# First layer norm folded into the feature projection, last plans set between quads

## What was changed

The matrix `centre` (the identity less 1/128 everywhere) is multiplied once with the 128x129 weights, which takes the mean out of each of their columns. The transposes then read x itself as it was loaded, the features are made with the centred weights, and the division by the deviation is the scale of the copy of the features out of PSUM, graph by graph, four copies in place of two. The four normalising copies of a batch on ScalarE are gone. Apart from this, the last three plans, which stood one behind the other after the last batch, are each put behind one of units 16, 17 and 18.

```diff
--- before.py
+++ after.py
@@ -100,10 +100,11 @@
         x_all = sb("x_all", [P, B, D])
 
         mask = sb("mask", [P, 2, G, N])
-        xn = sb("xn", [P, 2, G, D])
+        centre = sb("centre", [P, P])
+        w_centred = sb("w_centred", [P, D + 1])
         RING = 3
         adj_ring = sb("adj_ring", [P, RING, G, N])
-        xnT = sb("xnT", [P, G, N])
+        xT_here = sb("xT_here", [P, G, N])
         h_sb = sb("h_sb", [P, 2, G, D + 1])
         attT = sb("attT", [P, G, N])
         att = sb("att", [P, G, N])
@@ -206,12 +207,13 @@
         made, ident_made, tables_made, bias_done, bias_copied = (
             sem("made"), sem("ident_made"), sem("tables_made"), sem("bias_done"), sem("bias_copied"))
         pad_step, spare_out, pad_made, pads_out = sem("pad_step"), sem("spare_out"), sem("pad_made"), sem("pads_out")
-        a_summed, wT_done, wT_copied, ws_done, ws_copied = (
-            sem("a_summed"), sem("wT_done"), sem("wT_copied"), sem("ws_done"), sem("ws_copied"))
+        a_summed, wT_done, wT_copied, ws_done, ws_copied, wc_done, wc_copied, centre_made = (
+            sem("a_summed"), sem("wT_done"), sem("wT_copied"), sem("ws_done"), sem("ws_copied"),
+            sem("wc_done"), sem("wc_copied"), sem("centre_made"))
         w_high, w_low = sem("w_high"), sem("w_low")
         stats_made, mv_made, stats2_made, mv2_made = sem("stats_made"), sem("mv_made"), sem("stats2_made"), sem("mv2_made")
         log_made, guess_made, newton_step, back_made = sem("log_made"), sem("guess_made"), sem("newton_step"), sem("back_made")
-        normed, normed2 = sem("normed"), sem("normed2")
+        normed2 = sem("normed2")
         xT_done, xT_copied = sem("xT_done"), sem("xT_copied")
         h_done, h_copied = sem("h_done"), sem("h_copied")
         mask_made, counted = sem("mask_made"), sem("counted")
@@ -391,6 +393,8 @@
             pool.wait_ge(made, 1)
             pool.affine_select(out=ident[:], in_=ident[:], compare_op=ALU.not_equal, fill=1.0, base=0,
                                pattern=[[-1, P]], channel_multiplier=1).then_inc(ident_made, 1)
+            pool.wait_ge(ident_made, 1)
+            pool.tensor_scalar(centre[:], ident[:], -1.0 / D, None, ALU.add).then_inc(centre_made, 1)
             pool.memset(eps[:], EPS)
             pool.memset(ones[:], 1.0)
             pool.memset(reset[:], 1.0)
@@ -475,6 +479,8 @@
             act.activation(w_gatT[:], bank[0][:, 0:P], ACT.Copy).then_inc(wT_copied, 1)
             act.wait_ge(ws_done, 1)
             act.activation(w_gat_s[:, D:D + 1], bank[1][:, 0:1], ACT.Copy).then_inc(ws_copied, 1)
+            act.wait_ge(wc_done, 1)
+            act.activation(w_centred[:], bank[1][:, 128:128 + D + 1], ACT.Copy).then_inc(wc_copied, 1)
             act.wait_ge(tables_made, 1)
             act.wait_ge(bias_done, 1)
             act.activation(b1_cols[:].rearrange("p e c -> p (e c)"), bank[7][:, 0:E * C], ACT.Copy)
@@ -502,20 +508,11 @@
                     wait(act, elu_made, j)
                     act.activation(flat(exp_u), bank[u_bank(j)][:], ACT.Exp).then_inc(u_exp, 1)
 
-            def normalise(j):
-                if 0 <= j < NB:
-                    act.wait_ge(back_made, j + 1)
-                    wait(act, xT_done, j - 1)
-                    for g in range(G):
-                        last = act.activation(xn[:, j % 2, g, :], x_all[:, j * G + g, :], ACT.Identity,
-                                              bias=back[:, j % 2, 0, g:g + 1], scale=rstd[:, j % 2, 0, g:g + 1])
-                    last.then_inc(normed, 1)
-
             def copy_xT(j):
                 if 0 <= j < NB:
                     act.wait_ge(xT_done, j + 1)
                     wait(act, h_done, j)
-                    act.activation(flat(xnT), bank[0][:], ACT.Copy).then_inc(xT_copied, 1)
+                    act.activation(flat(xT_here), bank[0][:], ACT.Copy).then_inc(xT_copied, 1)
 
             def normalise2(j):
                 if 0 <= j < NB:
@@ -537,8 +534,12 @@
                     act.wait_ge(h_done, j + 1)
                     wait(act, u_done, j - 1)
                     wait(act, soft_step, (j - 2) * SOFT + 1)
-                    act.activation(flat(h_sb[:, j % 2, 0:3]), bank[5 if j + 1 < ZONE else 0][:, 0:3 * (D + 1)], ACT.Copy)
-                    act.activation(h_sb[:, j % 2, 3], bank[7 if j + 1 < ZONE else 2][:, 0:D + 1], ACT.Copy).then_inc(h_copied, 1)
+                    act.wait_ge(back_made, j + 1)
+                    home, other = (5, 7) if j + 1 < ZONE else (0, 2)
+                    for g in range(G):
+                        source = bank[other][:, 0:D + 1] if g == 3 else bank[home][:, g * (D + 1):(g + 1) * (D + 1)]
+                        last = act.activation(h_sb[:, j % 2, g], source, ACT.Copy, scale=rstd[:, j % 2, 0, g:g + 1])
+                    last.then_inc(h_copied, 1)
 
             def copy_x2T(j):
                 if 0 <= j < NB:
@@ -557,7 +558,6 @@
 
             for t in range(ZONE):
                 exps(t)
-                normalise(t - 1)
                 scale_mask(t - 2)
                 copy_xT(t - 1)
                 normalise2(t - 4)
@@ -969,9 +968,6 @@
                 back_part(t)
                 if n is not None:
                     place(n)
-            plan_after(len(GROUPS) - 1)
-            plan(len(PHASES) - 2)
-            plan(len(PHASES) - 1)
 
             for i in range(AFTER, NQ + 2):
                 add_bias(i - 2)
@@ -979,6 +975,9 @@
                     turned_low(i + 1)
                     find_dest(i + 1)
                 copy_y(i - 2)
+
+                if i - AFTER < 3:
+                    plan(len(PHASES) - 3 + i - AFTER)
             dve.wait_ge(gap_exp, 1)
             link(dve.tensor_scalar(gate[:, 1, :], gap[:], 1.0, None, ALU.add))
             link(dve.reciprocal(gate[:, 0, :], gate[:, 1, :]))
@@ -1000,7 +999,10 @@
             pe.wait_ge(wT_copied, 1)
             pe.wait_ge(a_summed, 1)
             pe.matmul(bank[1][:, 0:1], w_gatT[:], a_sum[:], start=True, stop=True).then_inc(ws_done, 1)
+
             pe.wait_ge(ws_copied, 1)
+            pe.wait_ge(centre_made, 1)
+            pe.matmul(bank[1][:, 128:128 + D + 1], centre[:], w_gat_s[:], start=True, stop=True).then_inc(wc_done, 1)
             pe.wait_ge(bias_in, 32)
             pe.transpose(bank[7][:, 0:E * C + E], b_rows[:], ident[0:E * C + E, 0:E * C + E]).then_inc(bias_done, 1)
 
@@ -1019,12 +1021,12 @@
 
             def turn_x(j):
                 if 0 <= j < NB:
-                    pe.wait_ge(normed, j + 1)
+                    pe.wait_ge(x_in[j % XS], j // XS * 16 + 16)
                     wait(pe, xT_copied, j)
                     if j + 1 >= ZONE:
                         pe.wait_ge(aT_copied, j)
                     for g in range(G):
-                        last = pe.transpose(bank[0][:, g * N:(g + 1) * N], xn[:, j % 2, g, :], ident[:])
+                        last = pe.transpose(bank[0][:, g * N:(g + 1) * N], x_all[:, j * G + g, :], ident[:])
                     last.then_inc(xT_done, 1)
 
             def features(j):
@@ -1035,9 +1037,9 @@
                         wait(pe, logit_copied, j - 3)
                         wait(pe, seats_read, sum(end <= j - 4 for _, end in GROUPS))
                     home, other = (5, 7) if j + 1 < ZONE else (0, 2)
-                    pe.matmul(bank[other][:, 0:D + 1], xnT[:, 3, :], w_gat_s[:], start=True, stop=True)
+                    pe.matmul(bank[other][:, 0:D + 1], xT_here[:, 3, :], w_centred[:], start=True, stop=True)
                     for g in range(3):
-                        last = pe.matmul(bank[home][:, g * (D + 1):(g + 1) * (D + 1)], xnT[:, g, :], w_gat_s[:], start=True, stop=True)
+                        last = pe.matmul(bank[home][:, g * (D + 1):(g + 1) * (D + 1)], xT_here[:, g, :], w_centred[:], start=True, stop=True)
                     last.then_inc(h_done, 1)
 
             def turn_attention(j):
@@ -1085,6 +1087,7 @@
                     pe.matmul(bank[2][:, 192:192 + E * m], ones[:], upto[:, :, 0:m], start=False, stop=True).then_inc(seated, 1)
 
             pe.wait_ge(bias_copied, 1)
+            pe.wait_ge(wc_copied, 1)
             for t in range(ZONE):
                 logits_of(t - 5)
                 turn_x(t - 1)
```

## The program it belongs to

```python
def _layernorm(x, axis=-1, eps=1e-05):
    m = jnp.mean(x, axis=axis, keepdims=True)
    v = jnp.var(x, axis=axis, keepdims=True)
    return (x - m) / jnp.sqrt(v + eps)

def _L0_gnn_ref(input, adj, W, a):          # W 128x128, a 256x1
    h = input @ W
    s = jnp.einsum('bnf,f->bn', h, a[:128, 0] + a[128:, 0])
    e = jax.nn.leaky_relu(s, 0.2)[:, :, None]
    att = softmax(jnp.where(adj > 0, e, NEG), axis=2)
    return jax.nn.elu(jnp.einsum('bij,bjf->bif', att, h))

def _L0_ffn_ref(x, Wg, bg, W1, b1, W2, b2): # 8 experts, 128 -> 512 -> 128
    top_w, top_i = jax.lax.top_k(xf @ Wg + bg, 2)
    top_w = softmax(top_w)
    # sum over the two chosen experts e of top_w * (gelu(xf @ W1[e] + b1[e]) @ W2[e] + b2[e])

x = x + _L0_gnn_ref(_layernorm(x), adj, W, a)
x = x + _L0_ffn_ref(_layernorm(x), Wg, bg, W1, b1, W2, b2)
```

## Where the time went without the edit

| what | value |
|---|---|
| time, median of 3 runs | 521.45 us |
| the profiled execution's own time | 521.62 us |
| its span in the trace | 519.9 us |
| TensorE (PE) busy | 374.6 us (72%) |
| VectorE (DVE) busy | 289.7 us (56%) |
| ScalarE (ACT) busy | 302.3 us (58%) |
| GpSimd (POOL) busy | 296.6 us (57%) |

### Profiler output for the unedited kernel

One profiled execution on the slowest core, in us unless ns is written; L12 is line 12 of the kernel. 1 busy time (PEld: TensorE's weight loads), 2 busy tenths in 40 slices (PEclk: granted clock), 3 DMA queues, 4 the chain that ended last, 5 costly groups with the idle time before them and its releaser, 6 DMA issues.

```text
span 519.9 us, 8563 instructions
## 1 busy us (share of the span) xinstructions
PE 374.6 (72%) x1852; PEld 284.4 (55%) x1852; DVE 289.7 (56%) x1219; ACT 302.3 (58%) x697; POOL 296.6 (57%) x331
## 2 busy tenths in 40 slices
PE   1537756556567999999999928999999999980000
PEld 0436746555455675676666615666668888870000
DVE  4375777676757587676578672333222323234891
ACT  3569857575637769678666412445435566663450
POOL 5021157575747127777777777777777543333551
PEclk9976666685766999999999977999999999995555
DMA  7735341615276444465466173659966789915992
GB/s 208 226 111 173 122 132 53 204 55 165 86 252 177 139 130 134 120 204 162 136 212 185 60 234 103 197 186 323 276 198 187 200 229 269 255 44 194 343 359 84
DMA packets 84514, 92.63 MB, mean 178 GB/s; under 512 B 8792, under 2 KB 64256, under 8 KB 84464
## 3 DMA queue, kind: packets, MB, share of 16 engines
q1 hardware_dynamic: 76048, 74.69, 47.6%
q0 software_dynamic: 8416, 17.38, 9.8%
HBM read 62.30 MB, written 29.75 MB: 177 GB/s over the span
## 4 chain that ended last, share of the span: by engine, by line
PE 51%; DVE 16%; ACT 11%; issue 7%; DMA 6%; POOL 4%; DVEq 1%; ACTq 1%; SPq 1%; POOLq 0%
PE bank L1139 20%; PE bank L1124 5%; PE bank L1128 4%; DMA y_buf<-y_dram 4%; PE bank L1131 4%; PE bank L1130 4%; ACT xn L510 3%; POOL rows_dram L460 3%; PE bank L1107 3%; ACT att L554 3%; PE bank L1150 2%; PE bank L1040 2%; DVE x_all L990 2%; PE bank L1050 2%; DVE yT L934 1%
## 5 line engine op out<-in xcount | busy, mean ns | idle before, releaser
L423 POOL DMA_INDIRECT y_dram<-y_sb,dest x135 | 130.7, 968 | 80.0 <-DVE y_sb L942 33.9
L460 POOL DMA_INDIRECT rows_dram<-pay,row_i x128 | 125.2, 978 | 62.8 <-issue 36.7
L1139 PE MATMUL bank<-act_h,w_now 128*128 128x512 f32 (+2 forms) x424 | 149.1, 452 | 15.9 <-DVE yT L934 15.8
L590 ACT ACTIVATE act_h<-bank,b_cols 128x512 f32<-128x512 f32 (+2 forms) x212 | 111.0, 532 | 72.1 <-PE bank L1131 41.5
L1139 PEld LDWEIGHTS bank<-act_h,w_now 128*128 128x128 f32 x424 | 71.0, 192 | 38.3 <-DVE yT L934 20.0
L942 DVE COPY y_sb<-bank 128x512 f32<-128x512 f32 (+2 forms) x53 | 26.4, 497 | 57.6 <-PE bank L1150 57.6
L1128 PE MATMUL bank<-xT_hi,w_now 128*128 128x512 f32 x100 | 51.4, 514 | 7.9 <-issue 6.9
L934 DVE TENSOR_SCALAR yT<-bank,b_cols 128x512 f32<-128x512 f32 (+2 forms) x53 | 29.5, 556 | 45.0 <-PE bank L1139 43.9
L1124 PE MATMUL bank<-xT,w_small 128*128 128x128 f32 (+1 forms) x224 | 48.0, 312 | 0.8 <-ACT act_h L590 0.8
L1027 PE MATMUL bank<-ident,xn 128*128 128x128 f32 x64 | 14.6, 368 | 39.0 <-ACT xn L510 38.2
L1130 PE MATMUL bank<-xT_lo,w_now 128*128 128x512 f32 x100 | 41.2, 412 | 0.2 <-DVE xT_lo L915 0.2
(11 more groups left out here) (150 smaller groups left out, 715.7 us busy)
## 6 DMA issues: line engine op xcount, KB each, us to landing
w_now<-in_L_ffn_W_dram SPq DMA_DIRECT2D x53, 256.0 KB, 4.5
w_now<-w_dram SPq DMA_DIRECT2D x25, 512.0 KB, 4.1
y_buf<-y_dram SPq DMA_DIRECT2D x16, 512.0 KB, 5.3
w_small<-in_L_ffn_W_dram SPq DMA_DIRECT2D x28, 256.0 KB, 3.8
xg<-rows_dram SPq DMA_DIRECT2D x25, 260.0 KB
x_all<-in_x_dram SPq DMA_DIRECT2D x16, 256.0 KB, 4.2
adj_ring<-in_adj_dram SPq DMA_DIRECT2D x16, 256.0 KB, 3.5
w_dram<-y_sb SPq DMA_DIRECT2D x8, 512.0 KB, 3.9
```

The source lines that it names most:

```text
L423: pool.indirect_dma_start(y_dram, bass.IndirectOffsetOnAxis(ap=dest[:, q % DESTS, t:t + 1], axis=0), y_sb[:, q % YS, t, :], None).then_inc ...
L460: pool.indirect_dma_start(rows_dram, bass.IndirectOffsetOnAxis(ap=row_i[:, k, j * G + g:j * G + g + 1], axis=0), pay[:, j % SLOTS, g, :], ...
L590: act.activation(act_h[:, i % 2, c, 0:rows_of(i)], bank[5 + c % 2][:, 0:rows_of(i)], ACT.Gelu, bias=column(b1_cols, which_expert, c)).then ...
L1139: pe.matmul(bank[7][:, 0:rows_of(q)], w2_now[:, q % W2S, c * P:(c + 1) * P], act_h[:, q % 2, c, 0:rows_of(q)], start=c == 0, stop=c == C - ...
```

## Forecast, written ahead of the run

It took ScalarE to bound the opening's steps, TensorE the mixed stage, and VectorE's plans to stall TensorE at 302 us. Sum: 521.45 - 3.5 - 3.5 - 1 - 9 = 504.5 us, taken as 505.5, between 500 and 512.

## Measured

New time over old: 0.9622, so faster.

The changed kernel takes 501.4 us (median of 4 runs, 500.82 to 504.95) against 522.04 us (4 runs) for the kernel before: the ratio is 0.9622, with a 95% interval of 0.9572 to 0.9673. Its profiled execution took 500.92 us and spans 499.2 us, 20.7 us less than before. The four executions took 500.92, 500.82, 501.88 and 504.95 us, at mean granted clocks of 0.871, 0.871, 0.867 and 0.846 of full speed.

What follows compares the result with a forecast made beforehand.

Steps and rivals of the forecast that it cites:

- the steps of the opening: Some ten ScalarE-bound steps after the first batch: net 0.4 us a step, 3.5 us in all to the first scatter.
- The first batch: Opening's serial chain: transposes need only x, features wait soon after the deviation, their copy ends near 13.5 us; 3.5 us gained.
- The scaled copies of the features: ScalarE, each opening step: four scaled copies at 0.32 us, 1.3 us against 0.67 us before; 0.65 us given back.
- The mixed stage: From 163 to 300 us: TensorE busy over 95% of the time, so ScalarE's relief gains 1 us at most.
- The last plans: At 302 us: spreading turns TensorE's 11.7 us wait into 5 us and avoids 2 us of slower matmuls; gain 9 us.
- The feared way to 526 us: Scaled PSUM copies at 0.6 us each delay every step's logits and gelus; clock falls in each plan's stall; slower: chance 0.03.

Runs made afterwards that it cites:

- the norm's part alone: The changed kernel with the last three plans back in a row behind the last batch, so only the layer norm's part remains; 509.44 us, ratio 0.9764.

## Looking back

### Why the prediction was right, and where its sizes were off

The forecast was 505.5 us, between 500 and 512; measured were 501.4 us, near the low end. The direction and the main mechanisms held; the term for the steps of the opening was half of what it should have been (3.5 us for 7.6), and the one for the plans too large (9 us for 6.6). That the total came within 4.1 us owes something to these two errors going opposite ways.

The main cause of the measured outcome is ScalarE's order of work in the opening, which gave 11.1 of the 20.7 us between the two profiled executions; the spread plans gave 6.6 us. Four normalising copies per batch (1.55 us before the next instruction can start) stood ahead of the attention scaling, whose own inputs came earlier; without them it starts 1.0 us sooner in each step. With the copies put back in their places, and nothing reading them, the changed kernel took 520.8 us in place of 501.4 us, though the transposes still read x directly: the opening alone became 15.2 us longer. So in the steps it is their place in ScalarE's program, and not the data that they made, that cost the time. In the first batch both count: the feature matmuls started at 14.65 us before, at 13.19 us with the unread copies and at 10.66 us without them, so 1.5 us are the data and 2.5 us the place. Not all that this kernel lost is the copies' place: of the 21.8 us between its profiled execution and the changed kernel's, 3.3 us came where the clock fell beside the last plans, and 2.0 us from VectorE instructions that were held longer.

- The first batch: forecast 3.5 us, measured 3.5 us (its feature copies end at 13.95 us and not at 17.45 us; the working had 13.5 us). That the features would soon be waiting, with the deviation ending last, did not hold: the transposes were held to 8.86 us by TensorE's start-up work, and the features were ready 1.7 us after the deviation.
- The steps of the opening up to the first scatter that the units wait for: forecast 3.5 us, from 0.4 us a step; measured 7.6 us (11.1 us less the 3.5). This is the step that was mis-sized. An ordinary step gained 0.5 us, since the scaled feature copies cost 0.49 us more than the plain ones (forecast 0.65 us), against 1.0 us from the scaling's earlier start. Three things were left out. At the first attention scaling the 1.0 us came without the copies' cost, which falls later. In a step that also chooses experts, VectorE ends last and waits only for the attention scaling (2.07 us before, 1.09 us after), so the longer feature copies cost nothing there and nearly all of the 1.0 us stays (0.93 to 0.97 us a step, read where no instruction was held): the sum charged them to every step. And 1.6 us is the luck of two engines: VectorE instructions with two SBUF inputs were held while GpSimd subtracted (one lasted 3.36 us in place of 0.27 us), and in the changed kernel the same subtractions cost less. With the subtractions left out of both kernels the opening's gain was 9.5 us, not 11.1 us.
- The scaled copies of the features: the row that the price was taken from, 0.32 us each, was close (1.15 us for four, against 1.3 us). Leaving the scale out changed the time by nothing (501.34 us), as GpSimd's scatters now limit the opening.
- The mixed stage: forecast at most 1 us, measured 1.6 us, in the changed kernel and with the norm's part alone (120.2 us from the 1st to the 14th unit's bias, against 121.8 us). TensorE had idled 5.6 us of it, and idled 4.7 us after; with the unread copies back the stretch was 121.5 us again, so most of the gain is ScalarE's relief.
- The last plans: forecast 9 us, measured 6.6 us in the trace. The one wait of 11.7 us and the slower interval behind it (8.95 us against 7.1 us, so 1.8 us; forecast 2 us) became three waits of 1.67, 2.03 and 2.97 us, 6.7 us where 5 us were forecast. The third plan is for 21 units, and from its start to the bias behind it 5.3 us pass, 1.3 us of it without a counted instruction of VectorE; I had given all three the length of the shorter ones.
- The worth of the plans also depends on the clock. They added 8 us to the norm's part (509.44 to 501.4 us), but by themselves gained only 3.75 us (517.95 us): there TensorE's granted clock fell to its half (0.50) behind the second and the third wait, which cost 4.5 us, where with the whole change it stayed at 1.00 through waits of nearly the same length. The forecast had put this risk into its way to slower and nothing of it into its sum; it struck the traces of three other kernels (2.9 to 4.5 us) and not that of the changed one. So there is luck in the 6.6 us; one of the changed kernel's own four executions took 504.95 us, at a mean clock of 0.846 in place of 0.87.

The feared way to 526 us asked for scaled copies of 0.6 us each; four took 1.15 us, 0.29 us each.

What stays open is why the clock falls behind the plans in one run and not in another, and how much of the 1.1 us between the first scatter and the first unit's bias belongs to the change: that stretch ran from 48.4 to 50.8 us over all kernels, in no order that goes with the changes.

### What to carry to other kernels

On an engine that takes its program in order, look for work that stands ahead of instructions whose inputs are ready: its length is charged to them up to the time at which their inputs come (here 1.0 of 1.55 us a step), whether anybody on the path needs its result or not. To see what a cheaper instruction is worth, do the sum for each kind of step by itself, by which engine ends last in it. And for a long job like the three plans, the pieces would have to be shorter than the slack of one unit, which no run here tried: pieces of 4 to 5 us in units of 7.1 us still made TensorE wait 1.7 to 3.0 us each.

### What the runs showed of the hardware

- A VectorE instruction with two SBUF inputs was held through two GpSimd subtractions, one after the other, and lasted 3.36 us in place of 0.27 us; another, of 4 elements a partition, lasted 0.98 us in place of 0.16 us. With writes of zeros of the same 128x512 elements in their place, which took 0.54 us against 1.27 us, none was held. Such holds come to 7.6 and 6.2 us in the openings of the two kernels, and taking the subtractions out gained 7.5 and 5.95 us there.
- A scale read from SBUF made an activation of 128x129 out of PSUM about 0.1 us longer (369 against 271 ns); four of them overlap to 1.15 us, so one starts every 0.26 us.
- TensorE's waits of 1.74, 1.84 and 3.12 us, with busy stretches of 7 to 9 us between them, passed at a granted clock of 1.00 in one kernel; waits of 1.74, 1.84 and 3.15 us in another brought it to 0.50, the lower of its two levels (1.2 GHz), behind the second and behind the third. Over the units around such waits the falls cost 2.9 to 4.5 us.
